# First image chunk of a small vision block in two half transfers on two queues

### Which function is being tuned?

```python
p = x.reshape(B, C, NP, PS, NP, PS).transpose(0, 1, 2, 4, 3, 5)   # C = 3, NP = 4, PS = 16
p = p.transpose(0, 2, 3, 1, 4, 5).reshape(B, NP * NP, C * PS * PS)
out = jnp.einsum('bnf,of->bno', p, W) + b + pos_emb               # W: 256 x 768
...
```

### What was edited?

The first image chunk comes in two transfers, one for each half of its pixel rows. The first stays on SyncE's queue; the second goes on ScalarE's queue between the first and the second chunk of weights, with a semaphore of its own for which ScalarE's regrouping waits. The one constant product behind the first weight unit is dropped. Of the four zero fills VectorE keeps one (half of `blocks`), and GpSimd does three.

```diff
+        ld_x0_second = sem("ld_x0_second")
...
+        def load_first_images(queue, part, done):
+            n = PS * NP * PS // 2
+            images = x.rearrange("b c (i r) w -> c b i (r w)", i=NP)[0, :, :, part * n:(part + 1) * n]
+            queue.dma_start(x_in[:, 0, part * n:(part + 1) * n], images).then_inc(done, 16)
...
             sp.dma_start(cst[:, 0:P], consts[:, 0:P]).then_inc(ld_ident, 16)
-            for c in range(CH):
+            load_first_images(sp, 0, ld_x[0])
+            for c in range(1, CH):
                 sp.dma_start(x_in[:, c], x.rearrange("b c (i r) w -> c b i (r w)", i=NP)[c]).then_inc(ld_x[c], 16)
...
-            unit_transposes(0)
-            keep_clock(1)
-            for u in (1, 2, 3):
+            for u in range(4):
                 unit_transposes(u)
...
             for c in range(CH):
+                if c == 1:
+                    load_first_images(act, 1, ld_x0_second)
                 act.dma_start(w_in[:, c], tok_W.rearrange("(a p) (c f) -> p c a f", p=P, c=CH)[:, c]).then_inc(ld_w[c], 16)
-            act.wait_ge(ld_x[0], 16)
+            act.wait_ge(ld_x0_second, 16)
             group_patches(nc.scalar, 0, 1).then_inc(x_grouped_act, 1)
...
-            for half in range(2):
-                nc.vector.memset((blocks, v_blocks)[half][:, 0:HPC // 2], 0.0).then_inc(zeros_dve, 1)
+            nc.vector.memset(blocks[:, 0:HPC // 2], 0.0).then_inc(zeros_dve, 1)
             dve.wait_ge(ld_x[0], 16)
             group_patches(nc.vector, 0, 0).then_inc(x_grouped_dve, 1)
...
+            nc.gpsimd.memset(blocks[:, HPC // 2:], 0.0).then_inc(zeros_pool, 1)
             for half in range(2):
-                nc.gpsimd.memset((blocks, v_blocks)[half][:, HPC // 2:], 0.0).then_inc(zeros_pool, 1)
+                nc.gpsimd.memset(v_blocks[:, half * HPC // 2:(half + 1) * HPC // 2], 0.0).then_inc(zeros_pool, 1)
```

More of the change, by code:

```diff
@@ L342, in _ @@
             sp.dma_start(w2_in[:], W2.rearrange("(a p) n -> p a n", p=P)).then_inc(ld_w2, 16)
-            sp.wait_ge(zeros_dve, 2)
-            sp.wait_ge(zeros_pool, 2)
+            sp.wait_ge(zeros_dve, 1)
+            sp.wait_ge(zeros_pool, 3)
             sp.wait_ge(k_rows_act, 2)
@@ L1485, in _ @@
             ternary_part(wpos, 0, 1, ALU.is_gt)
-            pool.wait_ge(zeros_dve, 2)
-            pool.wait_ge(zeros_pool, 2)
+            pool.wait_ge(zeros_dve, 1)
+            pool.wait_ge(zeros_pool, 3)
             pool.wait_ge(k_rows_act, 2)
```

### What does the profiler show before the change?

One profiled execution on the slowest core, in us unless ns is written; L12 is line 12 of the kernel. 1 busy time (PEld: TensorE's weight loads), 2 busy tenths in 40 slices (PEclk: granted clock), 3 DMA queues, 4 the chain that ended last, 5 costly groups with the idle time before them and its releaser, 6 DMA issues.

```text
span 95.8 us, 2998 instructions
## 1 busy us (share of the span) xinstructions
PE 84.3 (88%) x1209; PEld 72.5 (76%) x1209; DVE 65.7 (69%) x173; ACT 48.8 (51%) x119; POOL 49.2 (51%) x70
## 2 busy tenths in 40 slices
PE   3997999999998997999989999999999999994300
PEld 2366999998876776979879699979999999872200
DVE  4858786749866849888636799699447665668520
ACT  0446670051345584478759447990737934255400
POOL 7702256542505999992992496988203351014410
PEclk9999999999999999999999999999999999999965
DMA  1999899999970532100000000000000000100121
GB/s 16 383 386 343 164 329 216 248 304 282 261 272 10 142 86 58 42 24 0 7 0 7 0 3 7 0 0 0 0 0 7 0 0 4 54 0 0 27 87 50
DMA packets 9581, 9.15 MB, mean 95 GB/s; under 512 B 3552, under 2 KB 8544, under 8 KB 9568
## 3 DMA queue, kind: packets, MB, share of 16 engines
q1 hardware_dynamic: 8704, 8.05, 29.4%
q10 hardware_dynamic: 816, 0.79, 2.4%
q0 software_dynamic: 48, 0.13, 0.5%
HBM read 7.65 MB, written 0.52 MB: 85 GB/s over the span
## 4 chain that ended last, share of the span: by engine, by line
PE 65%; DVE 11%; POOL 9%; issue 5%; ACT 4%; POOLq 1%; DVEq 0%
PE bank L375 32%; PE bank L367 11%; PE bank L430 5%; POOL ternary_space L1441 4%; PE bank L468 4%; PE bank L480 4%; PE bank L494 3%; PE bank L590 2%; ACT early_r L821 2%; DVE early L1228 2%; POOL fw_in L1496 2%; PE bank L617 1%; POOL early_r L1459 1%; DVE x L1212 1%; PE bank L511 1%
## 5 line engine op out<-in xcount | busy, mean ns | idle before, releaser
L375 PE MATMUL bank<-early_r 128*128 128x256 f32 x88 | 12.3, 288 | 1.3 <-ACT early_r L981 0.8
L375 PEld LDWEIGHTS bank<-early_r 128*128 128x128 f32 x88 | 11.1, 190 | 2.0 <-ACT early_r L981 1.2
L375 PE MATMUL bank<-late_r,w_hi 128*128 128x256 f32 x64 | 11.6, 286 | 0.0
L948 ACT ACTIVATE ff_space<-bank,b1c 128x256 f32<-128x256 f32 x16 | 8.0, 500 | 6.7 <-PE bank L375 6.7
L844 ACT ACTIVATE early<-turned_rows 128x64 f32<-128x64 f32 x16 | 4.1, 255 | 10.7 <-DVE turned_rows L1065 10.6
L375 PEld LDWEIGHTS bank<-late_r,w_hi 128*128 128x128 f32 x64 | 9.3, 189 | 0.1
L367 PE MATMUL bank<-cst,early 128*128 128x128 f32 x44 | 7.9, 295 | 1.1 <-DVE early L1303 1.0
L1419 POOL TENSOR_TENSOR rstd<-var,neg_half 128x1 f32<-128x1 f32 (+1 forms) x7 | 4.7, 672 | 7.7 <-DVE var L1079 4.0
L375 PE MATMUL bank<-w_hi,early_r 128*128 128x256 f32 x40 | 8.3, 286 | 0.0
L1027 DVE TENSOR_TENSOR early_r<-bank,early_r 128x512 fp32r<-128x512 f32 x10 | 6.6, 686 | 2.2 <-ACT early_r L821 2.0
L367 PEld LDWEIGHTS bank<-cst,early 128*128 128x128 f32 x44 | 5.3, 148 | 3.4 <-issue 1.5
(11 more groups left out here) (165 smaller groups left out, 222.0 us busy)
## 6 DMA issues: line engine op xcount, KB each, us to landing
ff_space<-in_L_attn_W_dram SPq DMA_DIRECT2D x2, 1024.0 KB, 8.4
early<-in_x_dram SPq DMA_DIRECT2D x3, 512.0 KB, 6.2
early<-in_L_tok_W_dram ACTq DMA_DIRECT2D x3, 256.0 KB, 3.5
x<-in_L_tok_pos_emb_dram SPq DMA_DIRECT2D x4, 128.0 KB, 7.0
out_dram<-early SPq DMA_DIRECT2D x4, 128.0 KB
cst<-in_consts_dram SPq DMA_DIRECT2D x1, 456.0 KB, 7.3
blocks<-k_rows SPq DMA_DIRECT2D x3, 128.0 KB, 3.7
a_in<-in_L_attn_A_dram SPq DMA_DIRECT2D x1, 256.0 KB, 6.9
```

The source lines that it names most:

```text
L375: ins = nc.tensor.matmul(dst, lhs[i][a], rhs[i][b], start=first and n == 0, stop=last and n == len(passes) - 1, skip_group_check=check)
L948: ins = nc.scalar.activation(dst, bank[j % 4][:, (j // 4) * D:(j // 4 + 1) * D], ACT.Gelu, bias=b1c[:, j:j + 1])
```

### How fast was the old version?

| | before |
|---|---|
| median time (3 runs) | 97.98 us (97.55 to 98.21) |
| profiled execution: time / span | 97.61 us / 95.8 us |
| PE busy | 84.3 us (88%) |
| DVE busy | 65.7 us (69%) |
| ACT busy | 48.8 us (51%) |
| POOL busy | 49.2 us (51%) |
| mean granted TensorE clock | 0.979 |
| chain that ended last, by engine | PE 65%, DVE 11%, POOL 9%, issue 5%, ACT 4% |

### Did it help?

Slower: a run takes 1.6% more time than it did.

| | before | after |
|---|---|---|
| median time (20 runs each) | 97.97 us (96.78 to 98.84) | 101.06 us (98.18 to 102.89) |
| ratio | | 1.0162, 95% interval 1.0126 to 1.0199 |
| profiled execution: time / span | 97.61 / 95.8 us | 100.3 / 98.5 us |
| mean granted TensorE clock | 0.979 | 0.966 |

The medians differ by 3.2% and the ratio says 1.6%, because the ratio takes only runs within 1.5% of each kernel's fastest, and 13 of the 20 runs after lie above that, the profiled one of 100.3 us among them. On either count the change made the kernel slower.

What follows compares the result with a forecast made beforehand. The prediction took the start to be bounded by the first image chunk, landing at 6.04 us. From 97.98 us it took off 0.95 for the earlier cast and added 0.1 for loss on the way: 97.1 us, range 96.5 to 97.9.

Steps and rivals of the forecast that it cites:

- Both halves land near 5 us: Start of the kernel: two side-by-side half transfers of the first image chunk land near 5 us, where copies waited for 6.04.
- The dropped constant product frees 0.95 us of the chain: Start: with no constant product ahead of the image transposes, the first image cast starts near 6.7, not 7.68: 0.95 us earlier.
- About 1.1 us can be moved before the third image chunk would end last: Third chunk lands at 10.44, ScalarE's copy of it stands at 11.57: about 1.1 us of room before that load ends last.
- The shift passes on through the long stretch of products: TensorE has no gap from 13.29 for 5.79 us, so the earlier start reaches the end, less perhaps 0.1 us.
- The zero fills cost nothing: Start: zero fills on GpSimd add no time, as it has no other work before the second chunk.
- The other side: Without the product TensorE's clock halves, 2.56 us of matmuls between 9.0 and 11.6 double: 99.6 us; slower by over 1%: 0.11.

### Why was the prediction wrong?

The main cause, shown by moving the loads: the second image half stands ahead of the second weight chunk on ScalarE's queue, and that chunk, which TensorE wants next, then lands too late. In the trace after it landed at 10.29 us, 8.4 us after its issue and not 3.5 as before; its transposes had run at 7.91 before. With that chunk and the third moved to SyncE's queue, and all else as in the changed kernel, the time was 97.70 us against 97.69 for the kernel before (ratio 1.0016, 0.9969 to 1.0062, against 1.0162 for the change). In the trace after, the granted clock then stood at the lower level from about 10 to 13 us, behind two gaps of TensorE of 2.40 and 0.76 us. That made up about 1.5 of the 3.05 us lost there, an estimate from busy times, and the rest is waiting.

Point by point:

- *Both halves land near 5 us, since each has half of the bytes.* This step failed. The second half did (4.92), the first landed at 8.00 in that trace; in a run with the constant product put back they came at 5.58 and 5.42, and only the weight chunk was late. The estimate divided bytes by two and left out that ScalarE's queue was already full of weights. No bytes were added, but the 256 KB moved to that queue took somebody's turn there: from 2 to 4 us it moved 0.52 MB before, the first two weight chunks, and 0.50 MB after, the first weight chunk and the half. The Trainium skill (DMA: Bandwidth & Descriptors, Rules for kernel authors) says of another split, two transfers of disjoint partition halves, that they share the same engines and that one transfer is better. The halves here are of pixel rows; with both on one queue they came at 5.32 and 6.71, where one transfer had come at 6.04, 5.88 and 7.26 in three traces, so no run shows here that the half that ends last is earlier or later than the whole.
- *The weights were left out of the sum.* This is the step that decided the time. The prediction had no term for what stands behind the new transfer on ScalarE's queue. The second weight chunk's time from issue to landing went from 3.5 to 8.4 us, the third's from 8.0 to 11.6.
- *The dropped constant product frees 0.95 us of the chain.* Too large, and not for the end (its own times, a cast from 6.1 for 0.58 us against 7.68, give 1.00). Dropped alone, it let the first products start 0.62 us earlier (8.42 for 9.04) and left the time where it was (97.39 us against 97.13, ratio 0.9997).
- *About 1.1 us can be moved before the third image chunk would end last.* Wrong: the limit was read from one trace, where that chunk landed at 10.44. With the product dropped alone, and the transfers as before, it landed at 11.1. With two weight chunks ahead of it on SyncE's queue it came at 11.57, ScalarE waited 0.62 us for it, and of the 0.59 us by which the first products came earlier nothing was left at the long stretch (13.42 for 13.29).
- *The shift passes on through the long stretch of products.* Right, for a loss: that stretch started 3.05 us later, and the span was 2.7 us longer.
- *The zero fills cost nothing.* Right: VectorE and GpSimd were both idle behind theirs, and with the weight chunks on SyncE's queue, the fills as changed, no loss was left.
- *The other side: the product held the clock, without it 99.6 us.* The time went this way and the clock did fall, but the forecast's reason is not what the runs show, so its direction is luck. With the product dropped alone the clock stayed at 1.00 across a gap of 1.06 us. With the product put back into the changed kernel TensorE stood idle for 4.22 us, to 11.70, and the clock fell all the same (0.55 in the next stretch, in a run of 101.93 us); the median was 99.83 us against 97.13.

What stays open: why ScalarE's queue, which from 4 to 8 us moved more packets (374) than one weight chunk has (272), had the second chunk complete only at 10.29, and why the two queues take turns in whole chunks in the kernel before and run side by side in the changed one. All three kernels that load the first image chunk whole show the turns and all five that load it in halves do not, so the size of the first transfers goes with it; the traces do not show which DMA engine serves which queue in what order. Also open are what the changed kernel's seven shortest runs (98.18 to 99.25 us, the ratio of 1.0162) lost and where, as the trace is of one of 100.3 us; the 1% that stays with both halves on SyncE's queue and the weights alone on ScalarE's (98.03 us against 97.13); and what the product does for the clock in the runs without a trace: three of four with it put back had a mean clock of 0.982 or 0.983, yet two of these took 99.53 and 100.12 us, and four of ten with it alone dropped took 99.33 to 101.04 us at 0.960 to 0.966.

### What carries over to other kernels?

A transfer put on a second queue was paid here by what already stood on that queue: before moving one, list what is behind it there, and when each piece is wanted. The arrangement of two halves that cost nothing here left the first weight chunk and one image half alone on the second queue, and put all other loads on the first in the order in which they are wanted (97.70 us against 97.69); it gained nothing either. When a gap on TensorE and a lower clock stand together in a profile, look first for the load that made the gap; here, in the one trace with it put back, a filler product did not hold the clock over the 4.2 us wait that came after it.

### What did the runs show of the hardware?

- Two queues with work at the same time did not split the bandwidth evenly. In the kernel before, each moved whole chunks in turn (530 packets on ScalarE's queue against 121 on SyncE's from 2 to 4 us, then 14 against 105, then 251 against 47). The Trainium skill (DMA: Bandwidth & Descriptors, Queues, rings and completion order) says that each DMA engine goes round the queues and drains a whole packet, typically 9 to 17 descriptors, before it switches; turns of whole chunks in the kernel before fit that, if a packet of the trace, a row of about 1 KB (0.52 MB in 530), is taken as a descriptor: the 816 packets of the three weight chunks are 17 for each chunk and engine, an estimate. After the change both queues moved in every stretch read, so the rows do not show it there, and from 8 to 10 us ScalarE's got 138 packets to SyncE's 270.
- A transfer can be almost complete and still not landed: with the second and third weight chunk swapped in the kernel before, 229 packets of ScalarE's queue came between 5 and 6 us and the last ones at 11.64, with 8 packets between 8 and 10. In the kernel before, 251 packets of the third chunk came between 5 and 6 us, and it landed 8.0 us after its issue, at about 9.7.
- The same kernel takes different times: 98.18 to 102.89 us over 20 runs after the change, 96.78 to 98.84 before, on one core.
